# Contracting 128 rows in all six down matmuls of an expert tile, with 64 rows of zero weights

### What is the reference?

```python
x = x + xattn(layernorm(x), ctx, ctx, wq, wk, wv, wo, mask)      # 16 heads, 64 keys
# feed-forward of z = layernorm(x), then added to x:
probs = softmax(z @ w_router.T);  topw, topi = top_k(probs, 2);  topw /= sum(topw)
gate = silu(einsum('th,eih->eti', z, w_gate))                   # i = 704
up   = einsum('th,eih->eti', z, w_up)
down = einsum('eti,ehi->eth', gate * up, w_down)                # contracts 704
out  = einsum('eth,te->th', down, combine)                      # combine: topw at topi
```

### What does the change do?

The down weights are padded on the host from 704 to 768 rows with zeros, and stored as six chunks of 128 rows in one array instead of five chunks and a separate half chunk. One transfer loads them. VectorE moves the last two turned blocks of `hid` in one copy of 128 partitions instead of two (the second of 64), so that its semaphore counts one for each tile. The sixth matmul contracts 128 rows.

```diff
-        dn = region_a[:, 0:E * (IC - 1) * D].rearrange("p (e c n) -> p e c n", e=E, c=IC - 1)
-        dn_last = region_a[0:IL, E * (IC - 1) * D:].rearrange("p (e n) -> p e n", e=E)
+        dn = region_a[:, 0:E * IC * D].rearrange("p (e c n) -> p e c n", e=E, c=IC)
...
             sp.dma_start(dn, w_dn).then_inc(dn_loaded, 16)
-            sp.dma_start(dn_last, w_dn_last).then_inc(dn_loaded, 16)
...
             def turned(t):
                 dve.wait_ge(th_prod, t + 1)
-                dve.tensor_copy(hidt[:, 4], ps_h[:, 512:640]).then_inc(htb_ready, 1)
-                dve.tensor_copy(hidt[0:IL, 5], ps_h[0:IL, 640:768]).then_inc(htb_ready, 1)
+                dve.tensor_copy(hidt[:, 4:6], ps_h[:, 512:768].rearrange("p (c n) -> p c n", c=2))\
+                    .then_inc(htb_ready, 1)
...
             def down(t, e):
                 pe.wait_ge(hta_ready, t + 1)
-                pe.wait_ge(htb_ready, 2 * t + 2)
+                pe.wait_ge(htb_ready, t + 1)
                 pe.wait_ge(y_ready, t)
-                for c in range(IC - 1):
-                    pe.matmul(ps_y[:, 0:D], hidt[:, c],
-                              dn[:, bass.ds(e, 1), c].rearrange("p o n -> p (o n)"),
-                              start=(c == 0), stop=False)
-                pe.matmul(ps_y[:, 0:D], hidt[0:IL, IC - 1],
-                          dn_last[:, bass.ds(e, 1)].rearrange("p o n -> p (o n)"),
-                          start=False, stop=True).then_inc(y_prod, 1)
+                for c in range(IC):
+                    last = pe.matmul(ps_y[:, 0:D], hidt[:, c],
+                                     dn[:, bass.ds(e, 1), c].rearrange("p o n -> p (o n)"),
+                                     start=(c == 0), stop=(c == IC - 1))
+                last.then_inc(y_prod, 1)
...
-    full = (IC - 1) * P
+    dn_t = np.pad(dn_t, ((0, 0), (0, IC * P - I), (0, 0)))
...
-        "w_dn": np.ascontiguousarray(dn_t[:, :full].reshape(E, IC - 1, P, D).transpose(2, 0, 1, 3)),
-        "w_dn_last": np.ascontiguousarray(dn_t[:, full:].transpose(1, 0, 2)),
+        "w_dn": np.ascontiguousarray(dn_t.reshape(E, IC, P, D).transpose(2, 0, 1, 3)),
```

More of the change, by code:

```diff
@@ L66, with block_kernel @@
 LO_UNIT = 4096.0
-def block_kernel(nc, x, ctx_t, mask, wq, wk, wv, wo, w_router, w_gu, w_dn, w_dn_last, out):
+def block_kernel(nc, x, ctx_t, mask, wq, wk, wv, wo, w_router, w_gu, w_dn, out):
     ctx = ExitStack()
@@ L1223, in turn_h @@
                 pe.wait_ge(hta_ready, t)
-                pe.wait_ge(htb_ready, 2 * t)
+                pe.wait_ge(htb_ready, t)
                 for c in range(IC):
@@ L1264, in _ @@
             turn_h(0)
-            pe.wait_ge(dn_loaded, 32)
+            pe.wait_ge(dn_loaded, 16)
             pe.wait_ge(w_ready, 3)
```

### Where does the old version spend its time?

How to read it: one execution, slowest core, us unless ns; L and a number is a source line. 1 busy time by engine, 2 the same in 40 slices (tenths; PEclk the granted TensorE clock), 3 DMA queues, 4 the chain that set the end, 5 groups by cost and what they waited for, 6 DMA issues and landing times.

```text
span 521.4 us, 8763 instructions
## 1 busy us (share of the span) xinstructions
PE 416.4 (80%) x2369; PEld 281.8 (54%) x2370; DVE 240.9 (46%) x486; ACT 190.1 (36%) x296; POOL 177.7 (34%) x325
## 2 busy tenths in 40 slices
PE   3689937937815511599999999999999999999991
PEld 3244623623512301267767776777777777777660
DVE  4567946946934649833323333333333332333330
ACT  2437648746735550042322232223322232223220
POOL 3231251051042003724433443434443443344321
PEclk9999978969965855599999999999999999999996
DMA  9990101101101228002112221121212211221200
GB/s 312 423 409 2 40 2 40 41 1 40 42 1 40 80 95 349 20 22 41 21 32 38 35 36 26 30 40 31 30 30 40 40 26 30 40 40 25 34 10 0
DMA packets 16223, 34.38 MB, mean 66 GB/s; under 512 B 2736, under 2 KB 13232, under 8 KB 14992
## 3 DMA queue, kind: packets, MB, share of 16 engines
q1 hardware_dynamic: 8288, 24.22, 12.1%
q0 software_dynamic: 7488, 9.32, 11.0%
q10 hardware_dynamic: 432, 0.66, 0.4%
HBM read 25.79 MB, written 9.31 MB: 67 GB/s over the span
## 4 chain that ended last, share of the span: by engine, by line
PE 66%; issue 11%; DVE 7%; ACT 7%; POOL 4%; DMA 2%; SPq 1%; POOLq 0%; ACTq 0%; DVEq 0%
PE psum L1215 27%; PE psum L1234 16%; PE psum L1226 6%; PE psum L1237 5%; PE psum L1068 3%; ACT gu L644 2%; DVE gu L811 2%; PE psum L1200 2%; DMA wo_s<-in_wo 2%; PE psum L1096 1%; PE psum L1053 1%; POOL newton L342 1%; ACT gu L653 1%; DVE mx L771 1%; DVE region_a L775 1%
## 5 line engine op out<-in xcount | busy, mean ns | idle before, releaser
L1215 PE MATMUL psum<-gu,region_b 128*128 x936 | 148.9, 317 | 1.3 <-DVE region_b L857 1.3
L1215 PEld LDWEIGHTS psum<-gu,region_b 128*128 128x128 f16 x936 | 92.6, 99 | 48.1 <-issue 1.9
L518 POOL DMA_INDIRECT out<-region_b,s_cur x39 | 62.4, 1600 | 143.1 <-DVE region_b L980 86.9
L971 DVE SCALAR_TENSOR_TENSOR region_b<-psum,inv_tile,region_b 128x352 f32<-128x352 f32 x78 | 45.4, 584 | 103.0 <-PE psum L1215 101.1
L1234 PE MATMUL psum<-region_a,region_b 128*128 x390 | 90.7, 380 | 0.8 <-ACT region_b L713 0.8
L1234 PEld LDWEIGHTS psum<-region_a,region_b 128*128 128x128 f32 x390 | 71.1, 190 | 9.1 <-issue 1.0
L713 ACT ACTIVATE region_b<-psum 128x512 f32<-128x512 f32 x39 | 23.3, 598 | 124.8 <-PE psum L1226 124.8
L980 DVE TENSOR_SCALAR region_b<-psum,w_slot 128x256 f32<-128x256 f32 x39 | 18.9, 484 | 81.9 <-PE psum L1237 81.9
L707 ACT ACTIVATE region_b<-psum,inv_tile 128x352 f32<-128x352 f32 x78 | 43.2, 555 | 28.9 <-PE psum L1215 28.9
L501 POOL DMA_INDIRECT region_b<-z_rows,g_cur x39 | 42.1, 1079 | 33.9 <-POOL g_cur L498 32.8
L1068 PE MATMUL psum<-region_a 128*128 128x512 f32 x64 | 36.9, 661 | 8.3 <-DVE region_a L775 6.8
(11 more groups left out here) (167 smaller groups left out, 468.0 us busy)
## 6 DMA issues: line engine op xcount, KB each, us to landing
gu<-in_w_gu SPq DMA_DIRECT2D x8, 1408.0 KB, 19.8
region_a<-in_w_dn SPq DMA_DIRECT2D x1, 5120.0 KB, 15.5
region_b<-in_x SPq DMA_DIRECT2D x4, 512.0 KB, 6.6
out<-region_b SPq DMA_DIRECT2D x4, 512.0 KB, 3.0
z_rows<-z_s SPq DMA_DIRECT2D x4, 512.0 KB, 2.9
region_b<-z_rows,g_cur POOLq DMA_INDIRECT x39, 2.9
out<-region_b,s_cur POOLq DMA_INDIRECT x39, 3.8
region_a<-in_w_dn_last SPq DMA_DIRECT2D x1, 512.0 KB, 17.1
```

The costliest lines, as they stand in the source:

```text
L518: pool.indirect_dma_start(out=out, out_offset=bass.IndirectOffsetOnAxis(ap=s_cur[:, s:s + 1], axis=0), in_=y_out[:, s], in_offset=None, bo ...
L971: dve.scalar_tensor_tensor(hid[:, c * CW:(c + 1) * CW], pg[:, 2 + c, 0:CW], inv_tile[:, bass.ds(t, 1)], gate[:, c * CW:(c + 1) * CW], ALU. ...
L1215: last = pe.matmul(pg[:, c, 0:CW], z[:, k], gu[:, bass.ds(e, 1), part, k, c * CW:(c + 1) * CW] .rearrange("p o n -> p (o n)"), start=(k == ...
```

### How long did it take before?

| what | value |
|---|---|
| median of 3 runs | 523.82 us (522.68 to 525.3) |
| span of the profiled execution | 521.4 us |
| TensorE matmul (PE) busy | 416.4 us, 80% |
| TensorE weight load (PEld) busy | 281.8 us, 54% |
| VectorE (DVE) busy | 240.9 us, 46% |
| ScalarE (ACT) busy | 190.1 us, 36% |
| GpSimd (POOL) busy | 177.7 us, 34% |
| mean granted TensorE clock | 0.906 |
| chain of work that ended last | PE 66%, issue 11%, DVE 7%, ACT 7% |
| load of `dn` (5120 KB), issue to landing | 15.5 us |
| load of `dn_last` (512 KB), issue to landing | 17.1 us |

### What was predicted before the run?

TensorE was taken to bound the loop over 39 tiles; 0.32 us a tile, perhaps 0.05 more, made 12.5 to 14.4 us, taken as 13, off 523.8 us. Forecast 511.0 us, range 508 to 516.

### What happened to the run time?

Faster: a run takes 2.7% less time than it did.

The changed kernel takes 510.02 us (median of 4 runs, 507.63 to 512.15) against 524.31 us for the kernel before (median of 4, 522.68 to 525.3): a ratio of 0.9726, 95% interval 0.9689 to 0.9763, which is 12.4 to 16.3 us less.

What follows compares the result with a forecast made beforehand.

Steps and rivals of the forecast that it cites:

- TensorE bounds the loop: Loop over 39 expert tiles, some 290 us: gate and up matmuls idle 0.0 us, so distance between TensorE's matmul starts counts.
- the two gaps of 0.33 us in the weight loads: Idle before the 64-row load and the following transposes' load, 0.33 us each: TensorE draining at row-count changes; both should go.
- The sum: Down product of 2.88 us becomes twelve pitches of 213 ns, 2.56 us: 0.32 us a tile, perhaps 0.05 more from transposes.
- 64 rows of zeros cost nothing: Last down matmul padded to 128 rows: no added time, as the streamed columns stay 256.
- VectorE's single copy and the single transfer lie off the path: VectorE's two copies becoming one, and one weight transfer in place of two, were to gain nothing.
- a denser stream of matmuls is throttled: One 13 us slice at about half clock costs some 13 us more; with gaps that stay, 537 us; slower given 0.03.
- the gaps belong to instruction issue: Idle time ahead of the weight loads merely belongs to instruction issue, so 523.8 us stays; same given 0.06.

### Why was the prediction right?

The main cause: in the kernel before, the 64-row matmul at the end of each down product stood between 128-row ones, and TensorE did not load weights ahead across either border: the loads there began no sooner than their matmuls, where without the borders a load begins 0.21 us ahead. Each tile lost 0.35 us that way (7.39 us against 7.04), and TensorE is the limit in the loop over 39 tiles. The change removes both borders. With nothing but the 64 rows put back, the kernel took 523.4 us, 0.9993 (0.9965 to 1.0021) of the time before; with 128 rows it takes 510.0, 13.4 us less.

**That TensorE bounds the loop: right.** Gate and up matmuls stand idle 0.0 us in the loop before and after. The tile got shorter by what its matmuls saved, and no other engine became the limit at 7.04 us.

**That the two gaps of 0.33 us in the weight loads belong to the change of row count: right, and shown by order.** The prediction read the idle time ahead of the loads on both sides of the 64-row matmul as TensorE draining, that is finishing what is under way before it goes on. A kernel with two 64-row matmuls in a row at the end of each down product took 540.2 us; the same instructions with one of them moved to the front, so that there are four borders in a tile in place of two, took 555.9. In the first the loads show two gaps in a tile, in the second four. The Trainium skill, TensorEngine Tiling (Array Packing), Key Properties, says that a change of tiling mode drains TensorE. The traces agree with it as far as they go: the load waits 0.33 us behind the 256-column matmul at each such border. That a 64-row matmul takes a tiling mode of its own, and what happens inside the array, they don't show.

**The sum: the right terms, two of them a little off in opposite directions.** The prediction took the down product after the change as twelve matmuls at the pitch of their weight loads, 213 ns, for 0.32 us of gain in a tile, and added 0.05 us in the transposes behind it only as a "perhaps". The pitch came out at 2.59 / 12 = 216 ns, so that the down product gained 0.29 us, and the transposes did gain the 0.05 (0.71 to 0.66). The tile's 0.35 us over 39 tiles is 13.7 us, inside the predicted 12.5 to 14.4; the steady stretch of 37 tiles shows 12.7. The medians differ by 14.3 us, with an interval of 12.4 to 16.3 that holds these sums. 511.0 us was predicted, 510.0 measured; that they lie as close as 1 us is in part luck, as the four times of the changed kernel alone spread from 507.6 to 512.2.

A trap in that sum is worth naming. The gaps in the loads added up to 0.66 us in a tile, but loads run ahead of matmuls, so that only part of a gap is a gap between matmuls. Pricing the idle time of the loads would have given 25.7 us, nearly twice the gain. The distance between the starts of the matmuls gave the right one.

**That 64 rows of zeros cost nothing: right.** The 64 rows more had to add no time to the matmul itself. The second of two 64-row matmuls in a row costs 0.43 us, and one of 128 rows 0.43 us; this also rules out a price on each 64-row matmul in place of one on the border. A kernel whose last matmul contracts 96 rows took 510.4 us. Fewer rows made no matmul shorter here.

**That VectorE's single copy and the single transfer lie off the path: right.** Both stay in the kernel with the 64 rows put back, which at 523.4 us took the time of the kernel before.

**The rivals did not happen.** One was that a denser stream of matmuls is throttled, which together with gaps that stay was to give 537 us. The granted clock is 1.00 from 300 to 400 us in both profiles, with 627 matmul instructions in place of 600. The one stretch of the loop at a low clock, in tile 1 of the changed kernel's profile, stood behind an idle stretch of 2.28 us and not in the dense stream, and cost 1.7 us. The other rival was that the gaps belong to instruction issue, which would have left the time as it was. It falls with the two orders of the same instructions, 540.2 against 555.9 us.

### What carries over to other kernels?

Where TensorE is the limit, look for matmuls of 64 rows between ones of 128: in this kernel the sign was an idle stretch ahead of the weight loads on both sides of the odd one, marked as issue. Padding the contraction with zeros removed it, and here it added no columns and no instructions. Where a short chunk has to stay, put the 64-row matmuls next to each other, since the price is paid at the borders: here 0.35 us a tile for two borders, and 0.39 us more for two others. Price it by the starts of the matmuls, not by the idle time of the loads.

### What did the runs show of the hardware?

- 96 rows beside 128 cost nothing: its loads waited 26 ns each, about as those of 128 rows do (22 ns), where the first 64-row load of a tile waited 0.33 us. The Trainium skill, TensorEngine Tiling (Array Packing), Available Configurations, lists divisions of the array into 128, 64 or 32 rows; that 96 rows take the undivided array fits this, but only 64, 96 and 128 rows were run.
- Behind the shorter matmul the load waits less: 0.17 us behind the 128-column transposes of z, 0.33 us behind the 256-column down matmuls, in the same tile of the kernel with the 64-row matmuls apart. So a border's price is not one constant. I had put the two added borders at 0.34 us together, and they cost 0.39: 0.09 in the step from the transposes of z to the first down matmul (0.31 us against 0.22), and 0.30 inside the down product (3.61 us against 3.31).
- One stretch at the start of the loop runs at a clock that differs from profile to profile: the 24 gate and up matmuls of tile 1 took 3.75 us in four profiles, behind 0.98 to 2.10 us of idle TensorE, and 5.43 us in two, behind 2.25 and 2.28 us. These two are the changed kernel and one that has four borders in a tile, so the row counts don't decide it. Between single profiles it makes a difference of 1.7 us, which is a good part of why the two spans differ by 11.0 us where the medians differ by 14.3.
